# A transformer block's opening reordered, and the feed-forward bias moved to the last half batch

### Which function is being tuned?

```
shift_a, scale_a = split(cond @ wt_attn + bt_attn)
xn = layernorm(x, ln1_w, ln1_b) * (1 + scale_a) + shift_a
q, k, v = heads(xn @ wq + bq), heads(xn @ wk + bk), heads(xn @ wv + bv)
x = x + (softmax(q k^T / 4) v) @ wo + bo
shift_f, scale_f = split(cond @ wt_ffn + bt_ffn)
xn = layernorm(x, ln2_w, ln2_b) * (1 + scale_f) + shift_f
x = x + gelu(xn @ w1 + b1) @ w2 + b2
```

### What does the change do?

Ahead of the units, the loads are issued in another order and from other queues: x of batch 0, wt_attn, wq and wk on ScalarE's queue, the vectors needed first on SyncE's; w1 and w2 come behind the first stacks. The low parts of the weights are computed on GpSimd instead of VectorE. The q/k bias is made as rows of 256 columns and turned. The first q and k are split by ScalarE and VectorE straight from PSUM, and all four q/k projections of batch 0 and the statistics and normalisation of batch 1 stand ahead of the units. The value projections of batch 0 stand in unit 0 in four pieces. The 16 matmuls that kept TensorE busy before the units are gone (some stay or are added earlier in the opening). The bias of the feed-forward was made in unit 0 with float32 products from the raw w1; it is now made in the last half batch, from split parts. Its modulation is on GpSimd.

```diff
-            sp.dma_start(resid[:, 0, :, :], x_v[:, 0, :].rearrange("p (t d) -> p t d", t=T)).then_inc(x_in[0], 16)
             sp.dma_start(cond_rows, cond).then_inc(cond_in, 16)
-            for name, v, n in vectors:
-                sp.dma_start(attn[at[name]:at[name] + n, 0, 0:P],
-                             v.rearrange("(n p) -> n p", p=P)).then_inc(vec_in, 16)
+            for name, v, n in vectors[0:3]:
+                sp.dma_start(soon_rows[at[name]:at[name] + n, :],
+                             v.rearrange("(n p) -> n p", p=P)).then_inc(soon_in, 16)
             sp.dma_start(attn[0:C, 1, 0:P], bq.rearrange("(n p) -> n p", p=P)).then_inc(qk_rows_in, 16)
             sp.dma_start(attn[C:2 * C, 1, 0:P], bk.rearrange("(n p) -> n p", p=P)).then_inc(qk_rows_in, 16)
+            for name, v, n in vectors[3:]:
+                sp.dma_start(late_rows[at[name] - n_soon:at[name] - n_soon + n, :],
+                             v.rearrange("(n p) -> n p", p=P)).then_inc(late_in, 16)
+            sp.wait_ge(raw_in, 32)
             for n, w in ((2, wv), (3, wo)):
                 sp.dma_start(w_raw[:, n, :, :], w.rearrange("(c p) f -> p c f", p=P)).then_inc(raw_vo_in, 16)
+            sp.dma_start(wt_raw[:, 1, :, :], wt_ffn.rearrange("(c p) f -> p c f", p=P)).then_inc(wt_in[1], 16)
+            sp.dma_start(resid[:, 1, :, :], x_v[:, 1, :].rearrange("p (t d) -> p t d", t=T)).then_inc(x_in[1], 16)
             sp.dma_start(bo_bc[:, :], bo.rearrange("(a d) -> a d", a=1).to_broadcast([P, D])).then_inc(bc_in, 16)
             sp.dma_start(b2_bc[:, :], b2.rearrange("(a d) -> a d", a=1).to_broadcast([P, D])).then_inc(bc_in, 16)
-            sp.dma_start(w1_raw, w1.rearrange("(c p) f -> p c f", p=P)).then_inc(mlp_in, 16)
-            sp.dma_start(w2_raw, w2.rearrange("(f p) d -> p f d", p=P)).then_inc(mlp_in, 16)
-            sp.dma_start(resid[:, 1:4, :, :],
-                         x_v[:, 1:4, :].rearrange("p b (t d) -> p b t d", t=T)).then_inc(x_in[1], 16)
 
             def batch(i):
                 for g in range(steps(i)):
                     u = UB * i + g + 1
                     slot, m = (g + 1) % UB, ((g + 1) % UB) // 2
+                    if isinstance(u, int) and u in (2, 3):
+                        sp.wait_ge(scores_ok, TILES * (u - 2) + 1)
...
+            def load_first(stack, part, n):
+                for e in range(2):
+                    row, head = HALF * e + HD * n, PAIRS * HD * e
+                    sp.dma_start(stack[row:row + HD, 0, :, :].bitcast(F32),
+                                 part[head:head + PAIRS * HD, 0, :].bitcast(F32)).then_inc(stack_in[0], 16)
+
             sp.wait_ge(consts_ok, 1)
-            load_stacks(0, 0, 0, 0)
+            sp.wait_ge(qk_ok, 1)
+            load_first(q_stack, q_hi, 0)
+            load_first(q_stack, q_hi, 1)
+            sp.wait_ge(first_lo_ok, 1)
+            load_first(q_stack, q_lo, 2)
+            sp.wait_ge(first_lo_ok, 2)
+            load_first(k_stack, k_lo, 1)
+            sp.dma_start(w1_raw, w1.rearrange("(c p) f -> p c f", p=P)).then_inc(mlp_in, 16)
+            sp.dma_start(w2_raw, w2.rearrange("(f p) d -> p f d", p=P)).then_inc(mlp_in, 16)
             over_batches(sp, batch)
...
+            def weight_lo(n):
+                pool.wait_ge(w_hi_ok, n + 1)
+                src = w_raw[:, n, :, :]
+                hi, lo = wqkv["qk"[n]][0][:, :, :].bitcast(F32), wqkv["qk"[n]][1][:, :, :]
+                for c in range(C):
+                    for m in range(2):
+                        k = slice(P * m, P * m + P)
+                        last = pool.tensor_tensor(in_order(lo[:, c, k]), by_head_in_unit(src[:, c, k]),
+                                                  in_order(hi[:, c, k]), ALU.subtract)
+                last.then_inc(wqk_lo_ok, 1)
...
-            split_qk(0, 0)
-            split_qk(0, 1)
-
-            pool.wait_ge(mlp_hi_ok, 2)
-            pool.tensor_tensor(w1_lo[:, :, :], w1_raw, w1_hi[:, :, :].bitcast(F32), ALU.subtract).then_inc(mlp_lo_ok, 1)
-            pool.tensor_tensor(w2_lo[:, :, :], w2_raw, w2_hi[:, :, :].bitcast(F32), ALU.subtract).then_inc(mlp_lo_ok, 1)
+            weight_lo(0)
+            weight_lo(1)
+            plain_weight_lo(2)
+            plain_weight_lo(3)
...
+            inverse_root(1, stats_ok, var_eps_ok, rstd_ok)
+            normalise(1)
+            split_qk(0, 2)
+            split_qk(0, 3)
+            ffn_modulation()
+            pool.wait_ge(mlp_hi_ok, 2)
+            pool.tensor_tensor(w1_lo[:, :, :], w1_raw, w1_hi[:, :, :].bitcast(F32), ALU.subtract).then_inc(mlp_lo_ok, 1)
+            pool.tensor_tensor(w2_lo[:, :, :], w2_raw, w2_hi[:, :, :].bitcast(F32), ALU.subtract).then_inc(mlp_lo_ok, 1)
...
-            for n, w in enumerate((wt_attn, wt_ffn)):
-                act.dma_start(wt_raw[:, n, :, :], w.rearrange("(c p) f -> p c f", p=P)).then_inc(wt_in[n], 16)
-                act.dma_start(w_raw[:, n, :, :], (wq, wk)[n].rearrange("(c p) f -> p c f", p=P)).then_inc(raw_in, 16)
+            act.dma_start(resid[:, 0, :, :], x_v[:, 0, :].rearrange("p (t d) -> p t d", t=T)).then_inc(x_in[0], 16)
+            act.dma_start(wt_raw[:, 0, :, :], wt_attn.rearrange("(c p) f -> p c f", p=P)).then_inc(wt_in[0], 16)
+            for n, w in enumerate((wq, wk)):
+                act.dma_start(w_raw[:, n, :, :], w.rearrange("(c p) f -> p c f", p=P)).then_inc(raw_in, 16)
...
+            def take_first_qk(n, bank):
+                act.wait_ge(qk_mm, n + 1)
+                act.wait_ge(qk_bias_ok, 1)
+                act.activation((q_hi, k_hi)[n][:, 0, :], bank[:, :], ACT.Identity,
+                               bias=qk_bias_now[:, C * n:C * n + 1]).then_inc(qk_ok, 1)
...
+                            if (g, t) in ((0, 8), (0, 12)) and not (isinstance(i, int) and i == 0):
                                 take_qk(i, 2 + ((g, t) == (0, 12)))
-                            if (g, t) in ((1, 0), (1, 4)):
-                                take_v(i, int((g, t) == (1, 4)))
+                            if (g, t) in values_at(i):
+                                take_v(i, values_at(i).index((g, t)))
...
+            act.wait_ge(rows_turned, 1)
+            act.copy(vec_cols[:, 0:n_soon], shifted[2][:, 0:n_soon]).then_inc(cols_ok, 1)
+            act.copy(cond_cols[:, :, :].rearrange("p c b -> p (c b)"), shifted[2][:, 64:64 + C * B]).then_inc(cols_ok, 1)
...
-            take_qk(0, 0)
-            take_qk(0, 1, shifted[1])
+            act.wait_ge(bias_rows_mm, 1)
+            act.copy(bias_rows, scores[1][0:B, :]).then_inc(bias_rows_ok, 1)
+            take_first_qk(0, work)
+            take_first_qk(1, shifted[1])
+            act.wait_ge(qk_ok, 2)
+            for n in (0, 2):
+                for e in range(2):
+                    row, head = HALF * e + HD * n, PAIRS * HD * e
+                    act.dma_start(k_stack[row:row + HD, 0, :, :].bitcast(F32),
+                                  k_hi[head:head + PAIRS * HD, 0, :].bitcast(F32)).then_inc(stack_in[0], 16)
+            take_qk(0, 2)
+            take_qk(0, 3, shifted[1])
             act.wait_ge(mlp_in, 32)
             act.copy(w1_hi[:, :, :], w1_raw).then_inc(mlp_hi_ok, 1)
             act.copy(w2_hi[:, :, :], w2_raw).then_inc(mlp_hi_ok, 1)
...
+            def take_first_qk(n, bank):
+
+                dve.wait_ge(qk_ok, n + 1)
+                k = C * n
+                dve.scalar_tensor_tensor((q_lo, k_lo)[n][:, 0, :], bank[:, :], qk_bias_now[:, k:k + 1],
+                                         (q_hi, k_hi)[n][:, 0, :].bitcast(F32), ALU.add,
+                                         ALU.subtract).then_inc(first_lo_ok, 1)
...
+            take_first_qk(0, work)
+            take_first_qk(1, shifted[1])
+            dve.wait_ge(x_in[1], 16)
+            take_stats(1, range(T), bn_ok)
+            dve.wait_ge(bn_ok, 2)
+            columns(1)
+            mean_variance(1, stats_ok)
...
+                            if (g, t) == (1, 0):
+                                take_b1()
+                                dve.wait_ge(bias_ok, 3)
+                                hidden_columns(0, 0)
...
-                            if g == 0 and t % 2 == 1:
-                                hidden_bias(t // 2)
-                            if (g, t) == (1, TILES - 1):
-                                pe.wait_ge(bias_ok, 3)
-                            if (g, t) == (1, 0):
-                                pe.wait_ge(w_lo_ok, 4)
-                        if t % G == 0:
+                            if (g, t) == (0, 0):
+                                pe.wait_ge(w_lo_ok, 2)
+                                pe.wait_ge(bias_ok, 2)
+                                pe.wait_ge(mod_step, 8)
+                        if t % 2 == 0:
...
+                        if not live(i, B) and g == 0 and 4 <= t < 4 + FT:
+                            if t == 4:
+                                pe.wait_ge(max_ok, TILES * UNITS)
+                                pe.wait_ge(ffn_step, 7)
```

(137 more changed lines are left out.)

77 lines of the change are left out of this document (54 added, 23 removed).

### What did one profiled run look like?

How to read it: one execution, slowest core, us unless ns; L and a number is a source line. 1 busy time by engine, 2 the same in 40 slices (tenths; PEclk the granted TensorE clock), 3 DMA queues, 4 the chain that set the end, 5 groups by cost and what they waited for, 6 DMA issues and landing times.

```text
span 728.2 us, 13984 instructions
## 1 busy us (share of the span) xinstructions
PE 699.7 (96%) x4304; PEld 429.2 (59%) x4304; DVE 486.2 (67%) x937; ACT 445.5 (61%) x830; POOL 273.3 (38%) x234
## 2 busy tenths in 40 slices
PE   7999999999999999999999999999999999999997
PEld 7865434445444444444444544534378999999996
DVE  4167697887888888879788788788233545445410
ACT  3202677767777776867776777777954454445542
POOL 3563207306215223420630620310054566646653
PEclk8675799999999999999999999999999999999999
DMA  8322331222112211222122212220000000000001
GB/s 308 100 59 70 128 78 47 52 66 58 46 48 59 69 45 44 62 66 49 44 59 65 53 44 56 63 60 2 3 1 1 30 30 7 22 29 29 29 1 58
DMA packets 25143, 38.93 MB, mean 53 GB/s; under 512 B 6646, under 2 KB 10012, under 8 KB 25116
## 3 DMA queue, kind: packets, MB, share of 16 engines
q1 hardware_dynamic: 22876, 32.82, 17.4%
q10 hardware_dynamic: 2240, 5.77, 2.0%
HBM read 8.67 MB, written 4.19 MB: 18 GB/s over the span
## 4 chain that ended last, share of the span: by engine, by line
PE 77%; DVE 12%; issue 5%; ACT 1%; SPq 1%; POOL 1%; DMA 1%; DVEq 1%; ACTq 0%
PE work L848 14%; PE scores L848 12%; PE pv L916 12%; PE shifted L952 12%; PE scores L934 8%; DVE neg_max L754 7%; PE shifted L1129 6%; PE pv L1129 3%; PE scores L1129 3%; PE work L905 1%; PE work L867 1%; ACT probs L497 1%; SPq L310 1%; DVE at_lo L636 1%; PE pv L1004 1%
## 5 line engine op out<-in xcount | busy, mean ns | idle before, releaser
L754 DVE TENSOR_REDUCE neg_max<-scores 128x1 f32<-128x512 f32 x512 | 330.5, 683 | 89.3 <-PE scores L934 88.6
L497 ACT ACTIVATE probs<-shifted 128x512 f32<-128x512 f32 x504 | 276.7, 601 | 78.3 <-PE shifted L952 75.9
L934 PE MATMUL scores<-k_stack,q_stack 48*128 48x512 f32 x512 | 199.7, 473 | 12.8 <-DVE neg_max L754 9.5
L952 PE MATMUL shifted<-q_stack,k_stack 50*128 50x512 f32 x504 | 195.7, 459 | 0.1
L952 PEld LDWEIGHTS shifted<-q_stack,k_stack 50*128 50x128 f32 x504 | 81.2, 186 | 126.4 <-ACT probs L497 106.0
L916 PE MATMUL pv<-probs,v_ones 128*32 128x512 f32 x1024 | 137.3, 608 | 0.8 <-ACT probs L497 0.7
L433 POOL TENSOR_TENSOR q_stack<-probs,q_stack 128x512 fp32r<-128x512 f32 x64 | 82.8, 1299 | 99.7 <-ACT probs L573 94.7
L934 PEld LDWEIGHTS scores<-k_stack,q_stack 48*128 48x128 f32 x512 | 81.1, 191 | 33.3 <-DVE neg_max L754 25.6
L570 ACT ACTIVATE q_stack<-scores,b_now 128x512 fp32r<-128x512 f32 x64 | 44.1, 690 | 87.0 <-PE scores L848 87.0
L342 POOL TENSOR_TENSOR rstd<-mean_var,eps 128x4 f32<-128x4 f32 x16 | 3.2, 201 | 169.1 <-DVE mean_var L600 169.1
L356 POOL TENSOR_TENSOR q_hi<-q_lo,zero 128x512 fp32r<-128x512 f32 x16 | 16.6, 1039 | 95.9 <-ACT q_lo L460 95.9
(11 more groups left out here) (171 smaller groups left out, 1182.3 us busy)
## 6 DMA issues: line engine op xcount, KB each, us to landing
q_stack<-q_hi SPq DMA_DIRECT2D x128, 64.0 KB, 2.3
k_stack<-k_hi SPq DMA_DIRECT2D x128, 64.0 KB, 2.2
q_stack<-q_lo SPq DMA_DIRECT2D x64, 64.0 KB, 2.3
k_stack<-k_lo SPq DMA_DIRECT2D x64, 64.0 KB, 2.3
out_dram<-resid ACTq DMA_DIRECT2D x8, 512.0 KB, 2.7
probs<-in_L_cond_w_dram SPq DMA_DIRECT2D x2, 1024.0 KB, 9.5
resid<-in_x_dram SPq DMA_DIRECT2D x1, 2048.0 KB, 7.8
resid<-in_x_dram SPq DMA_DIRECT2D x1, 1536.0 KB, 14.8
```

What stands on the lines that cost most here:

```text
L497: act.activation(probs[:, kt % 2, h, :], bank[:, :], ACT.Exp, scale=float(HD) ** -0.5).then_inc(exp_ok, 1)
L754: dve.tensor_reduce(neg_max[:, g % 2, col:col + 1], score_bank(g, t)[:, :], AX.X, ALU.max, negate=True).then_inc(max_ok, 1)
L934: pe.matmul(score_bank(g, t)[:, :], q_stack[rows, g, pair, P * qt:P * qt + P], k_stack[rows, g, pair, :], start=True, stop=True).then_inc( ...
L952: pe.matmul(shifted_bank(i, slot, t)[:, :], k_stack[rows, slot, pair, P * kt:P * kt + P], q_stack[rows, slot, pair, :], start=True, stop=T ...
```

### How long did it take before?

| | |
|---|---|
| time, median of 3 runs | 732.23 us (731.74 to 735.67) |
| profiled execution: its time, its span | 730.31 us, 728.2 us |
| PE (TensorE matmul) busy | 699.7 us, 96% |
| DVE (VectorE) busy | 486.2 us, 67% |
| ACT (ScalarE) busy | 445.5 us, 61% |
| POOL (GpSimd) busy | 273.3 us, 38% |
| PEclk in the first 5 of 40 slices | 8, 6, 7, 5, 7 tenths; 9 from the sixth on |
| chain that ended last | PE 77%, DVE 12%, issue 5% |

### What happened to the run time?

The kernel now needs 0.92% more time.

The changed kernel takes 736.38 us (median of 18 runs, 734.59 to 746.39) against 731.41 us (18 runs, 728.73 to 735.67). The ratio is 1.0092, with a 95% interval of 1.0062 to 1.0122: slower by about 0.9%. Six of the 18 executions after the change took 743 to 746 us at a lower mean clock (0.940 to 0.944, the others 0.955 to 0.957), which lifts the ratio above that of the medians; the profiled execution is not one of them.

What follows compares the result with a forecast made beforehand. Single steps over several engines bound the opening, then TensorE (half clock in the first units) and VectorE's row maxima. Savings of 8.5 and 8 us, less 3 given back, took 732.2 to 718.5 us, range 709 to 727.

Steps and rivals of the forecast that it cites:

- the stated 709 to 727: Whole kernel: the range in us given around the predicted 718.5 us; faster by over 0.5% was given 0.92.
- about 5 us, of which 3 show: Last half batch: 48 narrow feed-forward bias products take about 5 us; with TensorE slack under ScalarE's exponentials, about 3 us show.
- The sum as written, 732.2 less 13.5: Whole kernel: 8.5 + 8 - 3 = 13.5 us off 732.2, stated as 718.5 us.
- The strongest way to slower: Units 2 and 3: without dummy matmuls the clock stays at half, some 10 us each, ending near 739 us; slower 0.04.
- 28 forecast: Opening: the first score comes at 28 us instead of 36.65, through a path shortened in four places.
- The projections for the second pair of units: Opening: run ahead of the units, about 5.2 us of TensorE at half clock, becoming the bound of the opening.
- the 12 products of the q/k bias: Opening: 12 products of 256 columns replace 24 narrow ones of 5.25 us, an estimated 2.6 us at the same clock.
- the term of 8 us: First score to first shifted scores: 26 us instead of 34, with work taken out and the granted clock still 0.50.
- The milder danger: Middle of unit 0: ScalarE waits on w1 and w2 before the first value eviction, stalling TensorE, up to 7 us.

### Why was the prediction wrong?

The forecast was 718.5 us, faster; the kernel is at 736.4 us, slower than the 731.4 before. The main cause is the 48 matmuls of 8 columns that make the feed-forward bias in the last half batch: from some 4.5 us after the first of them until 9 us after the last, TensorE's granted clock is at the lower of its two levels, 1.2 GHz. The last half batch is the step behind the attention units that has no score tiles. With these products left out and all else as after the change, the kernel took 721.1 us, 15.2 us less and within the stated 709 to 727, and the half batch went from 35.3 us at a mean clock of 0.71 back to 19.7 us at 1.00, its length before the change.

The step that failed is the term for these products, "about 5 us, of which 3 show"; the stage grew by 15.5 us. It took the pace of narrow products at half clock and halved it for a full clock. The pace was nearly right: six take 0.76 us at full clock, so 48 take 6.1 us. That the clock would stay up was not asked. An estimate of the split: full-width products at the same places, at full clock, lengthened the half batch by 1.1 us per us of TensorE, so 6.1 us would cost about 7 us, and the other 8 to 9 of the 15.5 us are half clock. Nor was TensorE slack there, as the term assumed: what is added shows in full. (The sum as written, 732.2 less 13.5, gives 718.7 and not 718.5; nothing hangs on it.)

That the clock fell with the narrow shape, and not with the amount of work, its packing or its place, was shown one by one. The same products two per tile over 24 tiles instead of six over 8 took 748.3 us, with half clock for some 41 us. Moved into a full unit of the last batch, among scores and value sums, they took 735.6 us, and the half clock had moved there. With 512 columns instead of 8, the same weights and places, the clock stayed 1.00, and 64 times the columns took no longer (734.9 us). The bias as 12 products of 512 columns and 8 small transposes took 724.9 us, 6.5 us under the kernel before, at 1.00. Why narrow products among wide ones lower the grant is not shown by these runs; nor do they always, since in the first unit of the kernel before four groups of four ran between the scores at a clock of 1.00, for 6.9 us. The Trainium skill, "TensorE: Matmul & The Clock Gate", section "HAM oscillation — how this bites in real kernels", traces a fall to gaps in which TensorE waits for data. Here no such gap is seen ahead of the fall: by its records, in which the ends of matmuls are modelled, TensorE was busy without a break for the first 21.5 us of the half batch, and the clock fell 5 us into it.

The strongest way to slower was named as a fall of the clock, but at the wrong place: units 2 and 3, for want of the dummy matmuls that kept TensorE busy before. There the clock came back about 12 us after the first shifted scores, as before the change.

As far as the first score the number came out, 27.1 us measured against 28 forecast and 36.65 before, but not by the path that was named, so it is in part luck. The projections for the second pair of units were to bound the opening, with 5.2 us at half clock. The clock was 1.00 from 14 to 25.8 us, these projections took 2.8 us, the 12 products of the q/k bias 1.4 us instead of 2.6, and TensorE then stood 1.34 us for the last transfer into the stacks. SyncE issues eight of these transfers one after another, some 0.6 us each.

From there to the first shifted scores 26 us were forecast and 31.1 measured (33.35 before), so the term of 8 us, the second that failed, was worth 2.3. Two parts are seen. The milder danger that was named, ScalarE standing on w1 and w2, happened: TensorE stood 2.5 us until the values were evicted at 38.6 us. With that eviction put ahead of the wait the stretch was 28.6 us, and the kernel took 732.6 us. And the stretch before was not at 0.50 as assumed: its mean clock was 0.61, and after the change it was 0.50. In the changed kernel the clock fell at 25.9 us, 2.9 us after the first of 24 products of 8 columns in the opening and 0.2 us after the last, and was back at 70 us. That is the order of events of the last half batch, but whether these products or the idle time that began with their end brought it down was not tried, nor how much of the rest the clock explains.

A term that was missing: between the first shifted scores and the last half batch the changed kernel lost 2.4 us. The trace points to one place. VectorE's copy of the q/k bias of a batch, 128 x 4 elements, has these lines before and after the change (its min, median and max in ns over 8 copies, six of them in the loop over the batches):

```profile
L622 DVE COPY qk_bias_now<-qk_bias x8: 170/437/704, 21.4 to 410.1; 128x4 f32 x6, 128x4 f32<-128x4 f32 x2
```

```profile
L712 DVE COPY qk_bias_now<-qk_bias x8: 170/1723/1731, 18.4 to 400.4; 128x4 f32 x6, 128x4 f32<-128x4 f32 x2
```

In batch 1 the timelines of VectorE and GpSimd show what it falls under (start, length, line, operation):

```profile
104.15 1.73 DVE L712 COPY qk_bias_now<-qk_bias 128x4 f32 x1
```

```profile
103.96 1.90 POOL L457 TENSOR_TENSOR xhat<-resid,mean_var 128x1024 f32<-128x1024 f32 x1
105.94 1.89 POOL L460 TENSOR_TENSOR xhat<-xhat,rstd 128x1024 f32<-128x1024 f32 x1
```

The copy ends just as GpSimd's subtraction over 128 x 1024 elements does (105.88 and 105.86 us). GpSimd now splits both q and k before it normalises, so its long operations stand at another time than before, and VectorE's copy falls under them. All six copies of the loop now take 1.72 or 1.73 us, where they took 0.42 to 0.47, and from one copy to the next the loop takes 59.25 us instead of 58.85; six times that difference is the 2.4 us. The Trainium skill, "SBUF — State Buffer", section "SBUF: two separate sides", says that VectorE (in a two-port mode or with two inputs in SBUF) and GpSimd take a shared pair of ports as an exclusive lock, and that the one that comes later blocks until the other's instruction is done. This trace agrees, with 1.73 us for a copy that takes 0.17 us where GpSimd was idle; whether this copy runs in such a mode is not shown here. That the order on GpSimd costs the 2.4 us was read from the traces and not tried.

### What carries over to other kernels?

Before moving small matmuls into a stretch, look at the granted clock that the stretch would keep: here 6 us of narrow products cost 15 us, since everything around them went to half clock with them, and for some 9 us after the last. Make such a product with the long side moving and turn the rows afterwards, or price it with the clock at half for its neighbours too. And a reordering on GpSimd also moves the times at which VectorE's short copies are held up.

### What was not expected of the hardware?

- TensorE's clock fell with no gap in TensorE's records. 3 to 5 us after the first narrow product it went from 1.00 to 0.50, while shifted scores and value sums ran between the products; it came back 6 to 9 us after the last one, whether they had been spread over 16 us (six per tile) or 39 us (two per tile). In the kernel before, groups of four narrow products also ran for 6.9 us at 1.00.
- Spreading them thin made it worse: 41 us of half clock instead of 20, 748.3 us instead of 736.4.
- A copy of 128 x 4 elements on VectorE took 1.73 us where GpSimd worked on 128 x 1024 elements, ten times the 0.17 us that it took with GpSimd idle.
